# A transformer layer on one core: another order of VectorE, ScalarE and GpSimd in the stage of the probabilities

**Profiler page.** How to read it: one execution, slowest core, us unless ns; L and a number is a source line. 1 busy time by engine, 2 the same in 40 slices (tenths; PEclk the granted TensorE clock), 3 DMA queues, 4 the chain that set the end, 5 groups by cost and what they waited for, 6 DMA issues and landing times.

```text
span 601.0 us, 9893 instructions
## 1 busy us (share of the span) xinstructions
PE 542.8 (90%) x3594; PEld 333.6 (56%) x3594; DVE 482.6 (80%) x922; ACT 457.6 (76%) x724; POOL 225.0 (37%) x189
## 2 busy tenths in 40 slices
PE   4879989999899998999989998999989999999994
PEld 3545556565565645655566554656546555575442
DVE  4899886987869886898769978689786988689871
ACT  2867677896788778878778867779778878887772
POOL 5674423532244321554125432254223433154300
PEclk9999999998999999999999999999999999999996
DMA  6950006100251005400071000710025000530000
GB/s 169 304 218 17 4 16 232 53 2 2 59 207 35 3 2 165 136 0 3 2 245 54 1 3 3 244 54 2 2 44 221 19 2 2 161 122 1 4 1 19
DMA packets 27377, 42.56 MB, mean 71 GB/s; under 512 B 2504, under 2 KB 17920, under 8 KB 25152
## 3 DMA queue, kind: packets, MB, share of 16 engines
q1 hardware_dynamic: 27040, 41.77, 21.3%
q10 hardware_dynamic: 288, 0.16, 0.1%
HBM read 26.82 MB, written 2.25 MB: 48 GB/s over the span
## 4 chain that ended last, share of the span: by engine, by line
PE 47%; DVE 33%; issue 9%; ACT 9%; DMA 1%; SPq 1%; POOL 0%; DVEq 0%; ACTq 0%; POOLq 0%
PE y L428 10%; DVE probs L910 10%; PE gate_up L370 6%; PE gate_up L372 5%; PE gate_up L371 5%; DVE row_max L901 5%; DVE u_buf L891 4%; DVE s_buf L896 4%; PE values_misc L474 4%; DVE row_max L902 3%; PE values_misc L444 2%; PE scores L444 2%; ACT scores L632 2%; PE scores L463 2%; PE values_misc L485 2%
## 5 line engine op out<-in xcount | busy, mean ns | idle before, releaser
L1080 POOL TENSOR_TENSOR aw_buf<-s_buf,comb_all 128x512 f32<-128x512 f32 x128 | 168.0, 1313 | 246.5 <-DVE s_buf L896 168.1
L370 PE MATMUL gate_up<-xn_hi,gu_lo 128*128 128x512 f32 x256 | 130.7, 511 | 10.9 <-DVE probs L910 5.9
L428 PE MATMUL y<-aw_buf,dn_t 128*128 128x512 f32 x256 | 137.3, 628 | 0.0
L686 ACT ACTIVATE probs<-probs 128x768 f32<-128x768 f32 x128 | 106.7, 844 | 37.9 <-DVE probs L910 36.6
L896 DVE SCALAR_TENSOR_TENSOR s_buf<-s_buf,u_buf 128x512 f32<-128x512 f32 x128 | 112.1, 875 | 4.3
L662 ACT ACTIVATE s_buf<-gate_up,gate_bias 128x512 f32<-128x512 f32 x128 | 87.6, 684 | 22.6 <-PE gate_up L372 20.7
L372 PE MATMUL gate_up<-xn_hi,gu_hi 128*128 128x512 f32 x256 | 100.9, 394 | 0.0
L371 PE MATMUL gate_up<-xn_lo,gu_hi 128*128 128x512 f32 x256 | 100.4, 392 | 0.0
L668 ACT ACTIVATE u_buf<-gate_up,up_bias 128x512 f32<-128x512 f32 x128 | 87.6, 685 | 2.5 <-PE gate_up L372 2.5
L910 DVE TENSOR_TENSOR probs<-scores,bias 128x768 f32<-128x768 f32 x64 | 60.8, 950 | 33.0 <-PE scores L463 32.9
L891 DVE TENSOR_SCALAR u_buf<-u_buf 128x512 f32<-128x512 f32 x128 | 71.2, 557 | 10.7 <-ACT u_buf L668 10.7
(11 more groups left out here) (116 smaller groups left out, 700.8 us busy)
## 6 DMA issues: line engine op xcount, KB each, us to landing
comb_all<-comb_dram SPq DMA_DIRECT2D x16, 1024.0 KB, 6.9
q_rows<-qk_hi SPq DMA_DIRECT2D x16, 256.0 KB, 6.3
k_rows<-qk_hi SPq DMA_DIRECT2D x16, 256.0 KB, 6.3
x_in<-in_x SPq DMA_DIRECT2D x8, 256.0 KB, 3.3
probs<-in_gu_t SPq DMA_DIRECT2D x8, 256.0 KB, 4.8
bias<-dist_dram SPq DMA_DIRECT2D x4, 512.0 KB, 5.9
q_rows<-qk_lo SPq DMA_DIRECT2D x8, 256.0 KB, 6.4
k_rows<-qk_lo SPq DMA_DIRECT2D x8, 256.0 KB, 6.1
```

Source lines behind the costliest of these rows:

```text
L370: nc.tensor.matmul(dst, lo, rhs_hi, start=True, stop=False)
L428: nc.tensor.matmul(Y.ps[:], dn_t[:, k, :], aw_buf[:, k % AW_SLOTS, :], start=False, stop=False).then_inc(slot_free, 1)
L686: nc.scalar.activation(p, p, ACT.Exp).then_inc(probs_ready, 1)
L1080: nc.gpsimd.tensor_tensor(aw_buf[:, k % AW_SLOTS, :], s_buf[:, k % SU_SLOTS, :], comb_all[:, k // 2, :], ALU.mult).then_inc(weighted, 1)
```

**Starting point.**

| | before |
|---|---|
| time, median of 3 runs | 601.15 us (601.1 to 602.31) |
| the profiled execution | 602.85 us, span 601.0 us |
| TensorE (PE) busy | 542.8 us, 90% |
| VectorE (DVE) busy | 482.6 us, 80% |
| ScalarE (ACT) busy | 457.6 us, 76% |
| GpSimd (POOL) busy | 225.0 us, 37% |
| chain that ended last | PE 47%, DVE 33%, issue 9%, ACT 9% |
| 207 to 236 us (probabilities of one tile) | PE 25.50, DVE 23.76, ACT 21.54, POOL 8.00 us busy of 29.00 |
| 236 to 254.5 us (after it) | PE 17.96, DVE 13.11, ACT 15.57, POOL 7.74 us busy of 18.50 |

**Task.**

```python
xn = layernorm(x)                                  # x: (16, 256, 128)
q, k, v = heads(xn @ Wq.T + bq), heads(xn @ Wk.T + bk), heads(xn @ Wv.T + bv)
sim = einsum('bhid,bhjd->bhij', q, k) + rel_emb[bucket] * SCALE + causal
attn = softmax(sim) @ v                            # 16 heads of 8
a = merge(attn) @ Wo.T + bo
logits = xn @ router_weight.T + router_bias
combine = softmax over the 4 largest logits, 0 for the other experts
gate, up = split(einsum('nd,ejd->nej', xn, gate_up_proj) + gate_up_bias)
gate, up = minimum(gate, 7), clip(up, -7, 7)
act = (up + 1) * gate * sigmoid(1.702 * gate)
f = einsum('ned,ne->nd', einsum('nei,edi->ned', act, down_proj) + down_bias, combine)
out = x + a + f
```

**Modification.** On VectorE, `clip_up` and `activate` of chunk 15 move from ahead of the bias additions to behind that of u = 6; `row_stats`, `mean_variance` and `add_eps` move from u = 16, 18 and 20 to u = 6, 10 and 12; `norm_heads(0)` from behind u = 24 to behind u = 22; `norm_heads(1)` and `normalise` from u = 28 and 26 to behind the last addition; and `norm_heads(2)` goes ahead of chunk 0 of the next tile. On ScalarE, `copy_heads` of the group before goes between the two exponentials of a group. On GpSimd, `split_x` goes ahead of `weigh(15)`. No instruction is added, dropped or resized.

```diff
--- before.py
+++ after.py
@@ -749,10 +749,10 @@
                     copy_x()
                 load_table(ACT.Exp)
                 for grp in range(8):
-                    for u in (4 * grp, 4 * grp + 2):
-                        exponents(u)
+                    exponents(4 * grp)
                     if grp:
                         copy_heads(grp - 1)
+                    exponents(4 * grp + 2)
                     if grp == 2 and not last:
                         copy_qk(0, M1)
                     if grp == 3 and not last:
@@ -983,14 +983,15 @@
                         split_gu(k // 2 + 3)
                     if t == 0 and k == 7:
                         normalise()
-                clip_up(CHUNKS - 1)
-                activate(CHUNKS - 1)
                 pr.skip(M1, 2)
 
                 for u, b, r, g in units(0, 32):
                     if t == 0 and u == 0:
                         dve.wait_ge(bias_whole, NG)
                     add_bias(u, b, r, g)
+                    if u == 6:
+                        clip_up(CHUNKS - 1)
+                        activate(CHUNKS - 1)
                     if not last:
                         if u == 0:
                             pr.skip(M0)
@@ -1013,27 +1014,27 @@
                             invert_total()
                             combine_weights()
                     if t + 2 < N:
-                        if u == 16:
+                        if u == 6:
                             row_stats()
-                        if u == 18:
+                        if u == 10:
                             mean_variance()
-                        if u == 20:
+                        if u == 12:
                             add_eps()
-                        if u == 26:
-                            normalise()
-                    if u == 24:
+                    if u == 22:
                         norm_heads(0)
-                    if u == 28:
-                        norm_heads(1)
+                norm_heads(1)
+                if t + 2 < N:
+                    normalise()
                 pv_done = pv_n.step(P_SLOTS // 4)
                 if not last:
                     pr.skip(M1, 2)
                     dve.wait_ge(PV.full, pv_done)
                     copy_v()
+                pr.skip(M1, 2)
+                norm_heads(2)
+                if not last:
                     clip_up(0)
                     activate(0)
-                pr.skip(M1, 2)
-                norm_heads(2)
                 norm_heads(3)
                 if not last:
                     for k in range(1, 4):
@@ -1116,6 +1117,10 @@
 
             def body(t, last):
                 for k in range(first_chunk(t) - 1, CHUNKS):
+                    if k == CHUNKS - 1:
+                        pr.skip(M1, 2)
+                        if not last:
+                            split_x()
                     weigh(k)
                     if t == 0 and k == 1:
                         repeat_bias(2)
@@ -1124,9 +1129,7 @@
                         round_gu(7)
                     if t == 0 and k == 3:
                         repeat_bias(3)
-                pr.skip(M1, 2)
-                if not last:
-                    split_x()
+                if not last:
                     pr.skip(M0)
                     split_qk(M1, M0)
                     reverse_x()
```

**Effect.** The edit saved 3.8% of the run time.

The changed kernel takes 579.31 us (577.57 to 580.64), the kernel before, on the same chip, 601.34 us: a ratio of 0.9623 with a 95% interval of 0.9592 to 0.9653, or 22.0 us less. The profiled execution took 580.64 us with a span of 578.8 us.

A forecast was written before the change was run, and what follows sets the result against it. In the stage of the probabilities a ring of scores, VectorE's additions, exponentials and value weighting was taken to set the pace, not TensorE alone. 6 x 2.2 + 2 x 1.2 = 15.6 us gained gave 585.5 us, range 577 to 596.

The forecast's parts named there:

- the one forecast: Stage of the probabilities: VectorE's work ahead of its bias additions shows as TensorE waits; moving it gains 15.6 us.
- The sum: TensorE's waits ended in the stage of the probabilities: 6 x 2.2 + 2 x 1.2 = 15.6 us gained.
- four waits: TensorE, stage of the probabilities: 0.42, 0.86, 0.71 and 0.93 us behind VectorE's work, 2.92 us per tile.
- only 2.2: Gain counted for each of six tiles, in us, out of 2.92 us of TensorE waits.
- ScalarE's queue: Expected to end some of TensorE's waits, so some 2.2 us counted per tile, not 2.92.
- all moved pieces stay as long: VectorE's four moved pieces: none dropped, each as long as before; statistics 0.86 us, layer normalisation 1.11 us.
- the idle 1.82 us: VectorE's idle time after the first addition, claimed to take in chunk 15 and most of the statistics.
- the last two tiles: Tiles without statistics, counted at 1.2 us of gain each.
- the heads' copy between two exponentials: ScalarE, stage of the probabilities: claimed to free the value bank sooner; no separate size given.
- The strongest case against the forecast: Second exponentials behind the copy, gap overfilled: 0.5 us lost in seven groups of eight tiles, 28 us, 613 us; slower 0.08.

**Why the prediction was right, and where its sum was short.**

585.5 us were predicted, in a range of 577 to 596; 579.31 us were measured. The gain was 22.0 us where 15.6 were forecast.

The main cause is the one forecast: VectorE did other work ahead of the bias additions (and of the head normalisations) that TensorE waited for. TensorE's waits for these fell from 21.0 to 4.4 us over the span, 16.6 of the 22.0 us. With the three moves on VectorE (chunk 15, the statistics, the first two head normalisations with the layer normalisation) and GpSimd's row split alone, and ScalarE's order and the place of the next tile's chunk 0 as before, the kernel took 579.99 us, a ratio of 0.9631 (0.9595 to 0.9668) against 0.9623 for the whole change. Each move put back by itself cost several microseconds: chunk 15, together with GpSimd's row split, 7.3 us (586.63), the statistics 7.1 (586.45), the normalisations 9.3 (588.57). What the row split does alone was not tested; with it back in its old place TensorE's waits show none for its rows.

- The sum took four waits, 2.92 us per tile, and then counted only 2.2, because ScalarE's queue was thought to end some of them. This is the term that was too small: an ordinary tile got 3.0 us shorter (71.01 to 67.99), which over six tiles is 4.9 of the 6.4 us that were missing. ScalarE took nothing more than before: TensorE's one wait for it in the stage was 0.39 us and is 0.36. Not every wait for VectorE went, though. Where TensorE needs the additions of u = 16 and 18 for its next scores, 0.17 and 0.42 us are left of 0.86; VectorE has no idle time ahead of them, and its comparison of the router's logits, which stands there, takes 1.22 us where it took 0.71.
- The sum left out a wait of 0.19 us just ahead of the first of its four, and the pairing of the scores. When VectorE empties the two score banks late and one by one, the scores of two pairs of heads follow each other: with chunk 15 put back, 1.23 us from the first of them to the product behind them, 0.42 of it a wait (275.35 to 276.58). With both banks free they run together, begun 0.06 us apart, in 0.44 us (206.50 to 206.94), which is 0.37 us less even without the wait. So 0.19 + 0.42 + 0.27 + 0.71 + 0.93 = 2.52 us of waits and 0.37 for the pairing make 2.9 of the 3.0 us. The Trainium skill, page "TensorE: Matmul & The Clock Gate", section "Part 3: Packing small matmuls — row/col tiling", says that products of few rows in different row groups of the array run at the same time; the trace agrees, with these 0.06 us between two starts.
- That all moved pieces stay as long was wrong. Chunk 15's activation took 1.65 us where it stood before and takes 0.69 us behind the addition of u = 6; with chunk 15 put back it is 1.64 us again. At its old place GpSimd was weighing chunk 14: with chunk 15 put back the activation began 0.29 us behind the start of that operation and ended 0.54 us behind its end. The Trainium skill, page "SBUF — State Buffer", section "SBUF: two separate sides", says that a VectorE operation with two inputs in SBUF, the memory that both engines work in, and a GpSimd operation that reads SBUF share a port pair, which the one that starts first holds for its whole instruction while the other waits. These times agree, though the activation ended 0.15 us sooner than a whole operation of 0.69 us behind GpSimd's would; and so does the bias addition, which has one input in the score bank (PSUM) and stayed at 0.94 us while GpSimd ran. Over the whole span the activations did not get shorter (112.1 us before, 111.8 now): another chunk's activation, in the next stage, now takes 1.65 us in place of chunk 15's, and with ScalarE's order and the next tile's chunk 0 as before all activations together take 104.5 us.
- That the idle 1.82 us takes in chunk 15 and most of the statistics was right: they ran over by about half a microsecond (the addition of u = 8 began at 210.57 us, its scores had ended at 210.02), and TensorE's next wait came only at 217.91 us.
- For the last two tiles 1.2 us each were counted, as they have no statistics. From the seventh tile's first addition to the eighth's it was 2.08 us (69.63 to 67.55); from the eighth's on to the end nothing was gained (34.0 against 34.4 us from its first addition, which stands earlier now by chunk 15).
- The granted clock was not in the sum. In the profile of the kernel before it fell to 0.50 in two stages, at a cost of 1.4 and some 1.5 us; in that of the changed kernel in no stage, but once in the first tile ahead of its stage. So some 3 us of the gain between the two profiled executions, less that one fall, are the clock's. In the last 12 us both had 0.50. With the statistics put back, or with the copy of the heads alone added to the kernel before, TensorE waits 1.19 us for an addition in six tiles, and in three of the six, in either kernel, the clock fell within 2 us after it. That longer waits bring the falls fits this but is not shown: tiles with the same waits fall or don't, two falls of the kernel before had no wait over 0.42 us in their stage ahead of them, and each kernel was profiled once.
- The prediction also counted on the heads' copy between two exponentials to free the value bank sooner; this had the wrong sign. Put back alone it gives 577.45 us, with a ratio of 0.9572 (0.9538 to 0.9605) against 0.9623 (0.9592 to 0.9653); the intervals overlap a little, but each of the seven tile periods in the profiles is shorter, 67.7 against 68.0 us for most. Alone in the kernel before, it cost 6.9 us (610.2 against 603.34). The strongest case against the forecast, a copy that holds up each second exponential by 0.5 us in seven groups, so had the right sign, but some 0.3 us per tile instead of 3.5: TensorE's wait for a copied bank (0.39 us) became a wait for the exponentials (0.36 us).

Part of what the copy costs has a place in the trace. With the copy alone added, ScalarE gives the query projection to GpSimd later relative to VectorE, and VectorE's comparison of the router's logits, which has two SBUF inputs, runs into GpSimd's work. The timelines of GpSimd and VectorE, first of the kernel before:

```profile
292.18 1.28 POOL L1071 TENSOR_TENSOR qk_lo<-qk,qk_hi 128x512 fp32r<-128x512 f32 x1 [6.99 <-ACT qk_hi L643]
```

```profile
293.06 0.69 DVE L856 SCALAR_TENSOR_TENSOR ahead<-diff,ahead 128x256 f32<-128x256 f32 x1
```

then with the copy alone added:

```profile
296.82 1.28 POOL L1072 TENSOR_TENSOR qk_lo<-qk,qk_hi 128x512 fp32r<-128x512 f32 x1 [7.62 <-ACT qk_hi L643]
```

```profile
297.06 1.32 DVE L856 SCALAR_TENSOR_TENSOR ahead<-diff,ahead 128x256 f32<-128x256 f32 x1
```

The comparison begins 0.88 us into GpSimd's operation in the first and 0.24 us into it in the second, and takes 0.69 and 1.32 us. TensorE waits for the additions behind it, in the kernel before:

```profile
296.76 0.44 PE L463 MATMUL gate_up<-q_rows,k_rows 32*128 32x256 f32 x4 [0.83 <-DVE probs L910]
```

and with the copy alone added:

```profile
299.75 0.44 PE L463 MATMUL scores<-q_rows,k_rows 32*128 32x256 f32 x4 [0.18 <-DVE probs L910]
301.39 0.44 PE L463 MATMUL gate_up<-q_rows,k_rows 32*128 32x256 f32 x4 [1.19 <-DVE probs L910]
```

That is 0.54 us more of waits at this place, in a tile that takes 0.3 us longer. In the changed kernel the comparison takes 1.23 us in the same tile, with the copy put back 1.11 us.

**What to carry to other kernels.**

On an engine that feeds a ring of two buffers, look at what stands in its list ahead of each instruction that frees a buffer: work that nobody waits for yet belongs in the engine's own idle time, and the waits of the engine behind it price the move, wait by wait. Test each part of a reordering by itself: here one of them, the copy of the heads, seems to cost some 2 us (577.45 us without it) inside a change that gained 22. When two engines work on the same memory, the order of one also sets how long the other's instructions last, so a duration read in one place needn't hold in another.

**What was not expected of the hardware.**

- A VectorE operation with two SBUF inputs that began during a GpSimd operation ended a nearly fixed time after it, wherever within it it began: 0.54 to 0.56 us for the activation of 128x512, which took up to 1.67 instead of 0.69 us, and 0.27 to 0.29 us for the comparison of 128x256, which took up to 1.32 instead of 0.42 us (the least of its kind). Both are some 0.14 us less than the operation lasts alone. Moving work off that overlap takes more than its own length out of the place it leaves, but it can bring another operation into such an overlap, as chunk 0's did here: the activations of 128x512 took 112.1 us in all before and 111.8 us after.
- Two pairs of 32-row products in different row groups cost TensorE 0.44 us together and 0.81 us, beside the wait, when they come apart, so a bank that comes free late costs its wait and the lost pairing.
- TensorE's granted clock fell to 0.50 in stages in which it was busy for 90 to 93% of the time (21.95 of 24.20, 22.03 of 24.50, 21.63 of 23.20 us) and no single wait for an addition was over 1.2 us; each fall cost a tile about 1.4 to 1.6 us.
